# Other stages' cells placed outside the gelu stretches, one maxima product inside, and the second normalisation's weights applied later

## The edit

The function `outside` maps the places of the retention, scan, front and routing cells from a quarter into its last 84%. The first `max` cell of a head group goes to the middle of the stretch, and the other seven each move up by one place. The last `pv` of a run and what follows it (`keep`, `turn_out`, `ctx`, `proj`), the routing, `k_rank` and `scatter` get later places, and the `pv` behind the third score step of a group comes ahead of that step's second half. The second normalisation is now two steps: the token's mean and root in one pass of VectorE, as in the other normalisations, and the weight and bias by channel in ScalarE's copy behind the transposes (for the routing) and in two VectorE products in `g_split` (for the experts).

```diff
--- before.py
+++ after.py
@@ -140,6 +140,11 @@
 BURST = 0.16
 
 
+def outside(cells):
+
+    return [(np.floor(4 * at) / 4 + (BURST + (1 - BURST) * (4 * at % 1)) / 4, cell) for at, cell in cells]
+
+
 def when_retention(n):
     first, span = n - 1.25, 0.76
     names = [("r_stats",), ("r_newton",), None, ("r_normal",), None, ("r_turn",), ("r_q",), ("r_k",), ("r_v",), ("r_kt",),
@@ -148,7 +153,7 @@
              ("r_spread", 2), ("r_pair", 4), ("r_sum", 1), ("r_pair", 5),
              ("r_spread", 3), ("r_pair", 6), ("r_sum", 2), ("r_pair", 7), ("r_sum", 3),
              ("r_gn", 0), None, ("r_gn", 1), ("r_gn", 2), None, ("r_gn", 3), None, ("r_out",)]
-    return [(first + span * i / len(names), (name[0], n, *name[1:])) for i, name in enumerate(names) if name]
+    return outside([(first + span * i / len(names), (name[0], n, *name[1:])) for i, name in enumerate(names) if name])
 
 
 def when_scan(n):
@@ -157,18 +162,20 @@
              ("s_rot", 0), ("s_rot", 1), ("s_scan", 0), None, ("s_scan", 1), ("s_back", 0), ("s_back", 1), ("s_phi",),
              ("s_turn", 0), None, ("s_turn", 1), ("s_stats", 0), ("s_stats", 1), ("s_newton",), None, ("s_scale",),
              ("s_norm", 0), ("s_norm", 1), ("s_norm", 2), ("s_norm", 3), ("s_out",)]
-    return [(first + span * i / len(names), (name[0], n, *name[1:])) for i, name in enumerate(names) if name]
+    return outside([(first + span * i / len(names), (name[0], n, *name[1:])) for i, name in enumerate(names) if name])
 
 
 def when_front(n):
-    out = [(n - 0.475, ("f_stats", n)), (n - 0.455, ("f_newton", n)), (n - 0.42, ("f_normal", n, 0)),
-           (n - 0.41, ("f_normal", n, 1)), (n - 0.39, ("f_turn", n)), (n - 0.365, ("f_q", n)), (n - 0.345, ("f_k", n)),
-           (n - 0.34, ("f_split_q", n)), (n - 0.315, ("f_v", n)), (n - 0.305, ("f_split_k", n))]
+    out = outside([(n - 0.48, ("f_stats", n)), (n - 0.46, ("f_newton", n)), (n - 0.41, ("f_normal", n, 0)),
+                   (n - 0.405, ("f_normal", n, 1)), (n - 0.38, ("f_turn", n)), (n - 0.355, ("f_q", n)),
+                   (n - 0.34, ("f_k", n)), (n - 0.33, ("f_split_q", n)), (n - 0.31, ("f_v", n)),
+                   (n - 0.295, ("f_split_k", n))])
     for t in range(NG):
         at = n + (t - 1) / 4
         out.append((at - 0.012, ("f_spread", n, t)))
         for i in range(2 * TT):
-            out.append((at + (BURST + (1 - BURST) * i / (2 * TT)) / 4 - 0.0001, ("max", n, t, i // 2, 1 - i % 2)))
+            place = BURST + (1 - BURST) * (i - 1) / (2 * TT) if i else BURST / 2
+            out.append((at + place / 4 - 0.0001, ("max", n, t, i // 2, 1 - i % 2)))
     return out
 
 
@@ -182,17 +189,17 @@
             out.append((here, ("s", n, step, 0)))
             out.append((here + (1 - BURST) / TT / 8, ("s", n, step, 1)))
             if step:
-                out.append((here + (1 - BURST) / TT / 8 + 0.005, ("pv", n, step - 1)))
+                out.append((here + (0.005 if kt == TT - 1 else (1 - BURST) / TT / 8 + 0.005), ("pv", n, step - 1)))
             if kt == 1 and t:
                 out += [(here + 0.005, ("keep", n, t - 1)), (here + 0.035, ("turn_out", n, t - 1))]
-    return out + [(n + 1.01, ("pv", n, STEPS - 1)), (n + 1.022, ("keep", n, NG - 1)),
-                  (n + 1.034, ("turn_out", n, NG - 1)), (n + 1.05, ("ctx", n)), (n + 1.068, ("proj", n))]
+    return out + [(n + 1.041, ("pv", n, STEPS - 1)), (n + 1.052, ("keep", n, NG - 1)),
+                  (n + 1.064, ("turn_out", n, NG - 1)), (n + 1.085, ("ctx", n)), (n + 1.1, ("proj", n))]
 
 
 def when_routing(r):
-    names = (("g_stats", 0.085), ("g_newton", 0.105), ("g_normal", 0.14), ("g_turn", 0.17), ("g_logits", 0.195),
-             ("g_split", 0.205), ("g_pick", 0.22), ("g_weigh", 0.245))
-    return [(r + 1 + at, (name, r)) for name, at in names]
+    names = (("g_stats", 0.085), ("g_newton", 0.11), ("g_normal", 0.15), ("g_turn", 0.18), ("g_logits", 0.205),
+             ("g_split", 0.215), ("g_pick", 0.235), ("g_weigh", 0.255))
+    return outside([(r + 1 + at, (name, r)) for name, at in names])
 
 
 def burst(m, i):
@@ -202,8 +209,8 @@
 
 def when_experts(m):
     b = 2 * m + 1
-    out = [(b + 1.27, ("k_rank", m))]
-    out += [(b + 1.305 + 0.0175 * i, ("scatter", m, i)) for i in range(4 * TT)]
+    out = [(b + 1.305, ("k_rank", m))]
+    out += [(b + 1.335 + 0.0165 * i, ("scatter", m, i)) for i in range(4 * TT)]
     for s in range(TILES):
         if m == RUNS // 2 - 1:
             at = burst(m, 0) + 0.1 * s
@@ -273,7 +280,7 @@
         b_v = sb("b_v", [P, P])
         b_o = sb("b_o", [P, P])
         w_o = sb("w_o", [P, P])
-        ln_wb = sb("ln_wb", [P, 2])
+        ln_wb = sb("ln_wb", [P, 4])
         w_gate = sb("w_gate", [P, NE])
         w_psi = sb("w_psi", [P, 2 * P])
         w_sgate = sb("w_sgate", [P, P])
@@ -473,7 +480,7 @@
                 load(b_o[:], a["L0_ffn_b_o"].partition_broadcast(P))
                 load(b_phi[:], a["L0_attn_b_b_phi"].partition_broadcast(P))
                 load(w_o[:], a["L0_ffn_w_o"])
-                for i, n in enumerate(("ln1_w", "ln1_b")):
+                for i, n in enumerate(("ln1_w", "ln1_b", "ln2_w", "ln2_b")):
                     load(ln_wb[:, i:i + 1], a["L0_ffn_" + n].rearrange("(p o) -> p o", o=1))
                 load(ln2_w[:], a["L0_ffn_ln2_w"].partition_broadcast(P))
                 load(ln2_b[:], a["L0_ffn_ln2_b"].partition_broadcast(P))
@@ -884,7 +891,8 @@
                 act.copy(ctxT[:], filled("ctx", n)[:]).then_inc(act_freed, 1)
 
             def g_turn(r):
-                act.copy(tT, filled("g_turn", r)[:]).then_inc(act_freed, 1)
+                act.activation(tT, filled("g_turn", r)[:], ACT.Identity,
+                               bias=ln_wb[:, 3:4], scale=ln_wb[:, 2:3]).then_inc(act_freed, 1)
 
             def g_pick(r):
                 act.wait_ge(g_gap, r + 1)
@@ -1197,19 +1205,14 @@
                 if r:
                     dve.wait_ge(g_lo, r)
                 dve.wait_ge(g_root, r + 1)
-                for t in range(TT):
-                    last = dve.scalar_tensor_tensor(tn[:, t, :], z[:, r % 2, t, :], m_mv[:, t, 0:1], ln2_w[:],
-                                                    ALU.subtract, ALU.mult)
-                link(last)
-                for t in range(TT):
-                    last = dve.scalar_tensor_tensor(tn[:, t, :], tn[:, t, :], m_small[:, 2, t:t + 1], ln2_b[:],
-                                                    ALU.mult, ALU.add)
-                last.then_inc(g_normed, 1)
+                normal(tn, z[:, r % 2], m_mv, m_small[:, 2, :]).then_inc(g_normed, 1)
 
             def g_split(r):
                 if r >= 2:
                     dve.wait_ge(xs_done, 16 * 4 * TT * (r // 2))
-                dve.wait_ge(g_normed, r + 1)
+                dve.wait_ge(act_freed, act_ring.count("g_turn", r))
+                link(dve.tensor_tensor(tn[:], tn[:], ln2_w[:].unsqueeze(1).broadcast_to([P, TT, C]), ALU.mult))
+                link(dve.tensor_tensor(tn[:], tn[:], ln2_b[:].unsqueeze(1).broadcast_to([P, TT, C]), ALU.add))
                 dve.tensor_copy(parts[:, r % 2, :, 0, :], tn[:]).then_inc(g_hi, 1)
 
             def g_logits(r):
```

## The computation

```python
def _L0_ffn_ref(x, ...):
    def layer_norm(x, w, b, eps=1e-05): ...
        return (x - mu) * lax.rsqrt(var + eps) * w + b
    def attention(x, w_qkv, b_qkv, w_o, b_o): ...
        scores = jnp.einsum('bqhd,bkhd->bhqk', q, k) / jnp.sqrt(jnp.float32(dh))
        probs = jax.nn.softmax(scores, axis=-1)
    def moe_ff(x, w_gate, w1, b1, w2, b2): ...
        probs = jax.nn.softmax(t @ w_gate, axis=-1)
        tw, ti = lax.top_k(probs, TOP_K)
        for e in range(N_EXPERTS):
            we = jnp.sum(jnp.where(ti == e, tw, 0.0), axis=-1)
            h = jax.nn.gelu(t @ w1[e] + b1[e]) @ w2[e] + b2[e]
            out = out + we[:, None] * h
    h = x + attention(layer_norm(x, ln1_w, ln1_b), w_qkv, b_qkv, w_o, b_o)
    return h + moe_ff(layer_norm(h, ln2_w, ln2_b), w_gate, w1, b1, w2, b2)
x = x + _L0_attn_a_ref(_layernorm(x), ...)     # retention
x = x + _L0_ffn_ref(_layernorm(x), ...)
x = x + _L0_attn_b_ref(_layernorm(x), ...)     # scan
x = x + _L0_ffn_ref(_layernorm(x), ...)
```

## The kernel as it stood

| | |
|---|---|
| median of 3 runs | 4026.98 us |
| profiled execution | 4023.36 us, span 4021.5 us |
| TensorE (PE) busy | 3390.8 us, 84% of the span |
| VectorE (DVE) busy | 2651.4 us, 66% |
| ScalarE (ACT) busy | 2553.2 us, 63% |
| GpSimd (POOL) busy | 1587.7 us, 39% |
| mean granted TensorE clock | 0.924 of full speed |

### Its profile

The page is one execution under the profiler, slowest core; times in us unless marked ns, Lnnn a source line. Parts: engine busy times, 40 slices in busy tenths (PEclk is TensorE's granted clock), DMA queues, the critical chain, the costliest instruction groups (busy, mean ns, idle before and its releaser), DMA issues. The chain is left out here.

```text
span 4021.5 us, 66841 instructions
## 1 busy us (share of the span) xinstructions
PE 3390.8 (84%) x25360; PEld 2185.8 (54%) x25360; DVE 2651.4 (66%) x5570; ACT 2553.2 (63%) x4979; POOL 1587.7 (39%) x1940
## 2 busy tenths in 40 slices
PE   3888999989888889898998989999898888888855
PEld 2444555656555456565555656655565555555544
DVE  4667567676677776767677676667767777777410
ACT  1445666666667676666766666676666666766733
POOL 1102225253363634426253442425344453635253
PEclk8788999989889899999999999999999989998877
DMA  6000223222223232323332232323223232322344
GB/s 215 1 1 14 95 78 120 78 96 87 87 98 99 97 103 94 106 80 105 95 111 89 96 101 84 117 79 113 88 95 101 82 110 87 112 92 94 114 142 149
DMA packets 219044, 382.67 MB, mean 95 GB/s; under 512 B 23784, under 2 KB 170600, under 8 KB 218600
## 3 DMA queue, kind: packets, MB, share of 16 engines
q0 software_dynamic: 55040, 255.34, 18.8%
q1 hardware_dynamic: 163688, 123.05, 10.2%
HBM read 297.05 MB, written 83.90 MB: 95 GB/s over the span
## 5 line engine op out<-in xcount | busy, mean ns | idle before, releaser
L1170 DVE TENSOR_REDUCE neg_max<-two 128x2 fp32r<-128x1024 f32 x1024 | 1245.5, 1223 | 643.9 <-PE two L698 636.1
L876 ACT ACTIVATE probs<-bank 128x512 f32<-128x512 f32 x2048 | 1115.3, 599 | 469.7 <-PE bank L718 466.2
L718 PE MATMUL bank<-Qs,Km 32*128 32x512 f32 x2048 | 620.7, 518 | 29.0 <-ACT probs L876 20.7
L801 PE MATMUL bank<-w_rows,hid 128*128 128x128 f32 x3840 | 574.5, 297 | 52.1 <-ACT hid L904 36.3
L730 PE MATMUL bank<-probs,val 128*32 128x512 f32 x4096 | 597.8, 658 | 5.1 <-ACT head_out L881 1.7
L801 PEld LDWEIGHTS bank<-w_rows,hid 128*128 128x128 f32 x3840 | 508.8, 205 | 156.0 <-ACT hid L904 55.6
L698 PE MATMUL two<-Km,Qs 32*128 32x512 f32 x2048 | 532.3, 517 | 70.6 <-DVE neg_max L1170 63.6
L904 ACT ACTIVATE hid<-bank,w_rows 128x256 f32<-128x256 f32 x960 | 385.5, 480 | 83.7 <-PE bank L791 76.1
L1418 POOL TENSOR_TENSOR y_sb<-y_sb,w_rows 128x256 f32<-128x256 f32 x240 | 179.2, 747 | 611.2 <-ACT y_sb L913 610.2
L698 PEld LDWEIGHTS two<-Km,Qs 32*128 32x128 f32 x2048 | 197.0, 190 | 394.1 <-DVE neg_max L1170 191.8
L1394 POOL DMA_INDIRECT xs<-parts,row_of x256 | 256.5, 1002 | 195.8 <-DVE w_row_of L1273 131.1
(11 more groups left out here) (261 smaller groups left out, 5906.1 us busy)
## 6 DMA issues: line engine op xcount, KB each, us to landing
xg<-xs SPq DMA_DIRECT2D x240, 256.0 KB
ys<-y_sb SPq DMA_DIRECT2D x240, 128.0 KB, 1.8
xs<-x SPq DMA_DIRECT2D x12, 640.0 KB, 16.6
x<-in_x SPq DMA_DIRECT2D x16, 256.0 KB, 3.6
xs<-parts,row_of POOLq DMA_INDIRECT x256, 2.4
y_g<-ys,row_of POOLq DMA_INDIRECT x256
out<-x SPq DMA_DIRECT2D x16, 256.0 KB, 2.5
w_rows<-all_w,w_row_of POOLq DMA_INDIRECT x240, 5.5
```

The lines of the kernel that those rows point to most:

```text
L718: pe.matmul(for_act("s", n, step, g)[:], Km[rows, t % 2, P * kt:P * (kt + 1)], Qs[rows, t % 2, :], start=True, stop=True).then_inc(act_fil ...
L801: last = pe.matmul(dst[:, 0:P], hid[:, tile % 2, c, P * h:P * (h + 1)], w2, start=(c == 0), stop=(c == HC - 1))
L876: act.activation(probs[:, step % 2, g, :], filled("s", n, step, g)[:], ACT.Exp, scale=SCALE).then_inc(act_freed, 1)
L1170: dve.tensor_reduce(neg_max[:, t % 2, qt, cols], filled("max", n, t, qt, half)[:].rearrange("p (g k) -> p g k", g=2), AX_X, ALU.max, negat ...
```

## Timing with the edit

Run time went up by 5.1%.

| | before | after |
|---|---|---|
| median | 4027.09 us (4 runs) | 4233.1 us (4 runs, 4221.18 to 4240.48) |
| profiled execution | 4023.36 us, span 4021.5 us | 4234.69 us, span 4232.9 us |
| TensorE busy | 3390.8 us (84%) | 3745.4 us (88%) |
| mean granted TensorE clock | 0.924 | 0.897 |

The kernel is slower: the ratio is 1.0506, with a 95% interval of 1.0479 to 1.0533. That is 206 us against a predicted gain of 22 us. One of the four runs of the experiment that puts the second normalisation back took 9392.66 us at a granted clock of 0.267, and the ratios compare undisturbed runs alone.

The account below looks back on a forecast made before the run. The prediction took TensorE to bound the kernel where the change acts. Gains of 15 us (normalisation waits) and 37 us (filled gaps), less 30 us (ScalarE exposed), net about 22 us faster: 4005 us, range 3950 to 4058 us.

Parts of the forecast that it names:

- the change removes almost no work and only moves products into gaps: TensorE: products leave the full gelu stretch for the 26 us behind it, where 2.87 us are idle; one maxima product enters.
- the sum: Whole kernel: gains of 15 us and 37 us, less some 30 us given back, net about 22 us faster.
- about half of the waits for the second normalisation go, 15 us in all: TensorE's waits for the second normalisation, 15.6 us over 2000 us: some 8 us of them go, 15 us in all.
- The two products that were to come behind the path: VectorE: two new whole-tile products, some 0.7 us each, were to come behind the path to the routing's transposes.
- the moved products fill a tenth of the gaps, 37 us in all: Behind each stretch: a tenth of TensorE's 2.87 idle us filled, 0.29 us for each of 128 head groups.
- a stretch with less other work shows more of ScalarE, 30 us: Emptied gelu stretch: TensorE's waits for gelus, 29.3 us over 2000 us, grow by half; some 30 us given back in all.
- The way to the other side that was named: Emptied stretches: TensorE waits on ScalarE's table load and gelus 0.4 us more in each of 128; about 4063 us; slower: 0.32.

## Review

### Why the prediction was wrong

The prediction was 22 us faster, and the kernel became 206 us slower. The main cause is that products which had run side by side on TensorE now run one behind the other. A maxima pair (two products for the row maxima) and the score pair beside it use two heads each, with 32 partitions to a head. When the pairs are of different halves of a head group, they start 0.01 us apart. When they are of the same half, the second starts 0.34 us later. The change moves seven of the eight maxima cells of a head group up by one place, and since the cells alternate between the halves, all seven lose their partner; the eighth goes into the gelu stretch, where no score pair stands beside it. TensorE was busy for 355 us longer over the same 25360 products. With only the order of the two halves turned round in the changed kernel, TensorE's busy time fell by 247 us and the kernel took 4114.3 us, against 4233.1. With the maxima cells back at their old places it took 4101.5 us. Turning the halves round in the kernel before, with every place kept, cost 138 us by itself. So 119 to 132 of the 206 us are this, with the lower clock that came along.

The Trainium skill, "TensorEngine Tiling (Array Packing)", section "Key Properties", says that different tiles can carry out weight loads and products in parallel. The trace agrees: 0.01 us apart on different partitions, 0.34 us on the same.

Point by point:

- That the change removes almost no work and only moves products into gaps is the step that failed. The work stayed, but the sum gave the move of the maxima no price, as if the length of a product did not depend on its neighbour in the order. The pairs that start together could be seen in the timeline of the kernel before.
- A maxima pair lost its overlap at a cost of some 0.23 us of busy time (238 us over 1024 pairs, in the kernel before with the halves turned round). Part of that is the clock: the mean granted clock fell with the overlap, from 0.924 to 0.905 in that run, and came back from 0.897 to 0.923 when the overlap was given back in the changed kernel. By the two traces, TensorE's busy time at the lower clock rose from 470 to 674 us. A maxima product took 0.79 us there and 0.50 us at the higher clock (medians), less than twice as long, so an estimate is that the clock made at most half of these 204 us, 102 of the 238, and the lost overlap at least 136.
- That about half of the waits for the second normalisation go, 15 us in all, was right in the direction and wrong in the net. With only the normalisation changed, that wait fell by 20.8 us (in the changed kernel, with the new places, it rose from 36.9 to 47.0 us), but the kernel became slower by 0.78% (interval 0.53 to 1.04), some 31 us. The two products that were to come behind the path stand ahead of the experts' choice in VectorE's order. ScalarE waited 45.4 us more for that choice, and TensorE 41.6 us more for the banks behind it. In the changed places, where TensorE's wait for those banks stays at 1.8 us, putting the normalisation back still gained some 27 us (ratios to the kernel before of 1.0160 and 1.0093), by a path that was not found.
- That the moved products fill a tenth of the gaps, 37 us in all, was not seen. With the new places alone, without the new normalisation and with the overlap kept, the kernel was slower by 0.93% (0.63 to 1.22), some 37 us. Which wait carries this stays open. The one that grew most is that for the normalised tokens, from 36.9 to 89.3 us, and no run tried it by itself. Waits for the experts' shares and the copied heads had appeared too, 32.7 and 28.0 us. They went when their cells were given more distance, but the time stayed at 4105.8 against 4101.5 us: TensorE was idle for 40 us less and busy for 41 us more.
- That a stretch with less other work shows more of ScalarE, 30 us, did not come in the kernel that was predicted: there the query products' wait for gelus fell from 49.4 to 23.5 us. Only with the maxima at their old places did it rise, to 75.6 us, 26 us more. That this is near the 30 us is luck, as that kernel has no maxima pair in the stretch.
- The way to the other side that was named, TensorE standing still behind ScalarE in the emptied stretches, with 4063 us, is not what happened either. TensorE's idle time fell, from 631 to 488 us; the loss is in its busy time.

The three parts were measured by themselves: 119 to 132 us for the overlap, about 31 for the normalisation (27 in the changed places) and about 37 for the places. Together they make 187 to 200 of the 206 us. The rest, 6 to 19 us, lies within the intervals of the parts taken together (8 to 14 us to either side for each).

### What to carry to other kernels

Where small products use parts of the array (here 32 of 128 partitions), a reordering has to be read by neighbours: list which products start together in the timeline, and see whether the new order still puts different partitions side by side. A move by one place in an alternating sequence turns every pair over. Work that is put behind one path, on an engine that issues in order, stands ahead of something else, so look at the next cells of that engine and who waits for them.

### What the runs showed of the hardware

Two pairs of products on the same 32-partition slices started 0.34 us apart, and on different slices 0.01 us apart.

The granted clock was lower in the kernel in which TensorE was busier: 0.897 at 88% busy, against 0.923 at 85% when only the order of the halves differed (0.894 to 0.902 against 0.910 to 0.923 over four runs of each). In the kernel before, turning the halves round went with 0.905 at 87% busy, against 0.924 at 84%. A lower clock itself makes busy time longer (a maxima product took 0.79 us at the lower level and 0.50 us at the higher), so this does not tell which came first. With the two levels of 1.2 and 2.4 GHz, 0.897 stands for 872 us at the lower level (2 x 0.103 x 4232.9), and 0.923 for 630 us (2 x 0.077 x 4091.5). One such fall is shown here, in the kernel after the change. The columns are the window, its length, the busy time (and count) of PE, PEld, DVE, ACT and POOL, the granted clock, the DMA share and GB/s.

```profile
2644.00:2648.00 4.00, 4.00 (x26) 1.91 (x25) 3.27 (x11) 2.95 (x7) 2.43 (x2) 1.00 0.42 167
2648.00:2650.50 2.50, 2.50 (x20) 1.10 (x18) 1.42 (x4) 2.12 (x5) 2.00 (x6) 1.00 0.00 0
2650.50:2652.00 1.50, 0.63 (x6) 0.42 (x4) 1.50 (x3) 0.00 (x0) 1.29 (x3) 1.00 0.22 87
2652.00:2656.00 4.00, 3.52 (x14) 1.50 (x14) 2.29 (x4) 2.64 (x5) 3.69 (x4) 0.75 0.52 168
2656.00:2660.00 4.00, 4.00 (x14) 1.00 (x14) 1.56 (x2) 2.27 (x4) 1.79 (x3) 0.50 0.67 209
```

TensorE was fully busy from 2644.0 to 2650.5 us, then idle for 0.87 of 1.50 us, and the clock fell to half behind that, where it stayed through 4.00 us of full busy time. What made it fall was not tried by itself.

Time that TensorE no longer spent idle came back as busy time. With the overlap given back, three kernels took 4101.5, 4105.8 and 4114.3 us, and in their profiled executions TensorE was idle for 684, 645 and 594 us and busy for 3418, 3459 and 3498 us. In the last of them a maxima pair stands alone in each stretch, and the granted clocks are 0.927, 0.919 and 0.923. How much of the busy time is the clock was not measured apart.
